# A transformer layer with a mixture of experts on one core: routing of the last batches, tables of blocks, the split of nine experts' weights, and fewer matmuls

### What does this kernel compute?

```
x = x + attention(layernorm(x))          # rope on q and k, causal softmax, product with Wo
t = layernorm(x)
scores = softmax(t @ Wg.T)               # 16 experts in 4 groups
gidx = top_k(max of each group, 2)       # other groups are masked
topi = top_k(masked scores, 4)
y = sum over the 4 experts e of scores[e] * (silu(t @ W1[e].T) * (t @ W3[e].T)) @ W2[e].T
z = (silu(t @ Ws1.T) * (t @ Ws3.T)) @ Ws2.T
out = x + y + z
```

### Which lines change?

It does this:
- **Routing.** The last three batches' `route` steps stand 0.15, 0.3 and 0.45 of a batch sooner in the order (`SOONER`).
- **Tables.** They become a stage `tables` of eight steps in the order, from 5.2 of the last batch on and not before the rank step 22 of route(15); they use banks 5 and 6. Each expert has at least one block. SP's zero fills are issued two ahead of the row loads, each on one of four semaphores; block j < 16 waits only for its own.
- **Experts.** Seven experts are split behind `attend`, each in two halves (ACT at steps 1 and 3 of five, DVE at 2 and 4, for 3 and 4 before). The other nine are 18 halves between the blocks 0 to 14 (`BETWEEN`); ACT's loop over the blocks takes each one step before DVE's, which is the same with `at == s` and `expert_lo`. `hidden(j)` waits for the experts up to j instead of all.
- **Fewer matmuls.** `attend` has one matmul for the two heads of a pair: 8 of 512 and 8 of 256 columns in a batch; values and Wo are permuted on the host to match. `shared` has three chunks of 128 (the last is padded with zeros): 9 matmuls in `down`, and one transpose for f=0, two for f=1. A block's `result` has five matmuls: chunk one of 112 rows with hi·hi, hi·lo, lo·hi; chunk two stacks the hi and lo parts of 64 rows on 128 partitions, once against the weights' hi and once against their lo. DVE therefore makes `up` in two pieces (the last 64 columns twice) and `upT_lo` in two subtractions of 128 columns.

```diff
+IA, IB = 112, 64
-NC_S = SI // IC
+NC_S = -(-SI // P)
+CHUNKS = ((0,), (1, 2))
+SOONER = {"route": [-0.15, -0.3, -0.45]}
-    runs = [[b + start, (end - start) / steps, stage, b, n]
+    runs = [[b + start + (SOONER[stage][b - B + 3] if stage in SOONER and b >= B - 3 else 0), (end - start) / steps, stage, b, n]
-    runs += [[0, 0.6 / 10, "load_wqkv", 0, 7], [0.1, 3.4 / 19, "setup", 0, 19],
+    runs += [[B - 1 + 5.2, 0.700 / 8, "tables", B - 1, 8], [0, 0.6 / 10, "load_wqkv", 0, 7], [0.1, 3.4 / 19, "setup", 0, 19],
...
-ON_ATTEND, ON_MIX = 9, 12
-EXPERT_STEPS = (5 * ON_ATTEND, 5 * ON_MIX, 5 * ON_MIX + 1)
+ON_ATTEND = 7
+EXPERT_STEPS = 5 * ON_ATTEND
+BETWEEN = [(h * (E - 1) // (2 * (E - ON_ATTEND)), ON_ATTEND + h // 2, h % 2) for h in range(2 * (E - ON_ATTEND))]
...
+            def zero_tail(x):
+                e.dma_start(rows_scr[bass.ds(tail_at[x], P), :], zero[:]).then_inc(d_tail[x % NTAIL], 16)
...
+                elif stage == "tables" and k == 2:
+                    find_tails()
+                    zero_tail(0)
+                    zero_tail(1)
...
-                w.wait_ge(d_tail, 16 * E)
+                if j < E:
+                    w.wait_ge(d_tail[j % NTAIL], 16 * (j // NTAIL + 1))
...
             for j in range(NBLK):
+                if j + 2 < E:
+                    zero_tail(j + 2)
                 load_rows(j)
+                for at, x, half in BETWEEN:
+                    if half and at + NXB + 1 == j and x + NST < E:
+                        load_expert(x + NST)
...
-                    width = S - kt * P
-                    for j in range(heads):
-                        h = 4 * g + first + j
+                    width = 2 * (S - kt * P)
+                    for j in range(heads // 2):
+                        h = 8 * (g // 2) + 2 * (g % 2) + first // 2 + j
                         ins = e.matmul(bank[SCORES[n % 2]][:, j * width:(j + 1) * width],
-                                       k_[0:MAXROW + 2, pair_of(h), kt * P:(kt + 1) * P], q[0:MAXROW + 2, h, kt * P:S],
+                                       k_[0:MAXROW + 2, pair_of(h), kt * P:(kt + 1) * P],
+                                       q[0:MAXROW + 2, h:h + 5:4, kt * P:S],
...
-                w.wait_ge(s_wexp, E)
+                w.wait_ge(s_wexp, 2 * min(j + 1, E))
...
-                product(ps[:, 0:D], lambda s, k: upT[j % 2][s][:, k, :],
-                        lambda m, k: weights(j, m, KT * SI + k * D, D, IC), NC_E).then_inc(s_y)
+                first = [weights(j, m, KT * SI, D, IA) for m in range(2)]
+                rest = [weights(j, m, KT * SI + D, D, P) for m in range(2)]
+                parts = ((hi[0:IA, 0, :], first[0]), (hi[0:IA, 0, :], first[1]), (lo[:], first[0]),
+                         (hi[:, 1, :], rest[0]), (hi[:, 1, :], rest[1]))
...
+                for at, x, half in BETWEEN:
+                    if max(at - 1, 0) == s:
+                        expert_hi(x, half)
...
-                e.tensor_tensor(up[j % 2][:], silu[:], bank[(2, 3)[j % 2]][:, I:SI], ALU.mult).then_inc(s_up)
+                e.tensor_tensor(up[j % 2][:, 0:I], silu[:], ps[:, I:SI], ALU.mult)
+                e.tensor_tensor(up[j % 2][:, I:I + IB], silu[:, IA:I], ps[:, I + IA:SI], ALU.mult).then_inc(s_up)
...
+                lo_of((hi[0:IA, 0, :], upT_lo[j % 2][:]), ps[0:IA, 0:P])
+                lo_of((hi[IB:P, 1, :], hi[IB:P, 1, :]), ps[IB:P, P:2 * P]).then_inc(s_upT)
```

More of the change, by code:

```diff
@@ L122, in plan @@
         if stage == "experts":
-            more = "attend" if k < EXPERT_STEPS[0] else "mix" if k < EXPERT_STEPS[1] else "shared"
-            if (more, B - 1) not in done:
+            if ("attend", B - 1) not in done:
                 continue
+        if stage == "tables" and k == 0 and ("ranks", B - 1) not in done:
+            continue
         if stage == "setup" and k == 1 and ("load_wqkv", 0) not in done:
@@ L135, in plan @@
         run[6] += 1
-        if run[6] == (n if stage != "experts" else EXPERT_STEPS[2]):
+        if stage == "route" and k == 22:
+            done.add(("ranks", b))
+        if run[6] == (n if stage != "experts" else EXPERT_STEPS):
             done.add((stage, b))
@@ L235, in layer_kernel @@
         stage_part.close()
-        hidT = [pair(f"hidT{i}", [IC, NC_S, P]) for i in range(TPB)]
+        hidT = [pair(f"hidT{i}", [P, NC_S, P]) for i in range(TPB)]
         xn2 = [sb1(f"xn2_{i}", [P, TPB, ROW], F32) for i in range(NXN)]
@@ L270, in layer_kernel @@
         silu = sb2("silu", [P, I], F32)
-        up = [sb2(f"up{i}", [P, I], F32) for i in range(2)]
-        upT = [pair(f"upT{i}", [IC, NC_E, P], part2) for i in range(2)]
+        up = [sb2(f"up{i}", [P, I + IB], F32) for i in range(2)]
+        upT = [sb2(f"upT{i}", [P, 2, P], F32R) for i in range(2)]
+        upT_lo = [sb2(f"upT_lo{i}", [IA, P], F32R) for i in range(2)]
         yb = [sb2(f"yb{i}", [P, D], F32) for i in range(NYB)]
@@ L280, in layer_kernel @@
         part3.close()
-        d_const, d_zero, d_stage, d_tail = (sem(f"d_{x}") for x in ("const", "zero", "stage", "tail"))
+        d_const, d_zero, d_stage = (sem(f"d_{x}") for x in ("const", "zero", "stage"))
+        d_tail = sems("d_tail", NTAIL)
         d_scr = sems("d_scr", 2)
@@ L501, in sync_program @@
                     load_experts(k)
-            w.wait_ge(s_tab, 1)
-            for x, reg in enumerate(load_registers(e, "tail", tail[0:1, 0:E])):
-                at = e.snap(reg, min_val=0, max_val=E * CAP - P)
-                e.dma_start(rows_scr[bass.ds(at, P), :], zero[:]).then_inc(d_tail, 16)
-            for x in range(min(ON_MIX + NST, E), E):
-                load_expert(x)
             def load_rows(j):
@@ L679, in turn_hid @@
                 w.wait_ge(s_hid[i], 2 * b + f + 1)
-                for c in range(2):
-                    ins = e.transpose(ps[0:IC, c * P:(c + 1) * P], hid[i][:, c * IC:(c + 1) * IC], ident[:])
+                w.wait_ge(s_pad, 2)
+                for n, c in enumerate(CHUNKS[f]):
+                    ins = e.transpose(ps[:, n * P:(n + 1) * P], hid[i][:, c * P:(c + 1) * P], ident[:])
                 ins.then_inc(s_hid_turned[i])
@@ L785, in turn_hidden @@
                 w.wait_ge(s_upT, j - 1)
-                w.wait_ge(s_exp, 4 * PASS * B)
-                for c in range(NC_E):
-                    ins = e.transpose(ps[0:IC, c * P:(c + 1) * P], up[j % 2][:, c * IC:(c + 1) * IC], ident[:])
-                ins.then_inc(s_up_turned)
+                w.wait_ge(s_tab, TAB_PICKS)
+                e.transpose(ps[:, 0:P], up[j % 2][:, 0:P], ident[:])
+                e.transpose(ps[:, P:2 * P], up[j % 2][:, IA:IA + 2 * IB], ident[:]).then_inc(s_up_turned)
             def result(j):
@@ L1373, in vector_program @@
                     hidden_lo(s - 2)
+                for at, x, half in BETWEEN:
+                    if at == s:
+                        expert_lo(x, half)
             for f in range(NF):
```

230 lines of the change are left out of this document (125 added, 105 removed).

### What did one profiled run look like?

The page is one execution under the profiler, slowest core; times in us unless marked ns, Lnnn a source line. Parts: engine busy times, 40 slices in busy tenths (PEclk is TensorE's granted clock), DMA queues, the critical chain, the costliest instruction groups (busy, mean ns, idle before and its releaser), DMA issues.

```text
span 951.9 us, 21706 instructions
## 1 busy us (share of the span) xinstructions
PE 801.8 (84%) x6599; PEld 738.6 (78%) x6630; DVE 689.5 (72%) x2256; ACT 484.4 (51%) x1220; POOL 519.5 (55%) x510
## 2 busy tenths in 40 slices
PE   3578999999999999999998731999999999999700
PEld 3467788888888888888887621999999999999700
DVE  4646778889898899889977864666666666666434
ACT  4244555555455554545546432666666666666400
POOL 4132334656556555656556464577777777777700
PEclk9778999999999999999999765999999999999955
DMA  3645664568655775566613567788888888878698
GB/s 128 167 120 150 179 181 123 173 194 229 152 182 177 209 196 163 179 179 193 171 53 128 198 237 233 125 133 131 128 129 129 132 133 128 130 130 132 73 360 349
DMA packets 111963, 157.92 MB, mean 166 GB/s; under 512 B 13067, under 2 KB 94955, under 8 KB 111851
## 3 DMA queue, kind: packets, MB, share of 16 engines
q1 hardware_dynamic: 83963, 115.48, 41.0%
q0 software_dynamic: 26736, 36.85, 24.6%
q10 hardware_dynamic: 1152, 4.19, 1.1%
HBM read 74.52 MB, written 81.43 MB: 164 GB/s over the span
## 4 chain that ended last, share of the span: by engine, by line
PE 61%; DVE 13%; DMA 7%; issue 6%; SPq 4%; POOL 4%; ACT 4%; POOLq 0%; DVEq 0%; ACTq 0%
PE bank L551 39%; PE bank L591 4%; PE bank L635 4%; PE bank L769 3%; PE bank L788 3%; PE bank L619 3%; DMA acc<-acc_scr 2%; SPq L532 2%; PE bank L595 2%; DVE stats L1044 2%; DVE rope_b L1075 2%; ACT probs L875 2%; POOL roped L1427 2%; POOL roped L1425 1%; DMA qk_scr<-ropeds_lo 1%
## 5 line engine op out<-in xcount | busy, mean ns | idle before, releaser
L1483 POOL DMA_INDIRECT acc_scr<-yb,token x143 | 222.2, 1554 | 97.6 <-DMA acc_scr<-yb,token 51.5
L1454 POOL DMA_INDIRECT rows_scr<-xn,rows_of x128 | 133.8, 1045 | 56.8 <-issue 30.8
L551 PE MATMUL bank<-wexp,xbT_hi 128*128 x572 | 151.7, 347 | 0.0
L1089 DVE TENSOR_REDUCE row_max<-bank 128x2 f32<-128x512 f32 (+1 forms) x192 | 128.5, 680 | 19.5 <-PE bank L595 18.2
L875 ACT ACTIVATE probs<-bank 128x512 f32<-128x512 f32 x192 | 110.4, 604 | 31.4 <-PE bank L635 31.1
L551 PE MATMUL bank<-wexp,upT_hi 88*128 x572 | 120.1, 302 | 0.1
L591 PE MATMUL bank<-kst,qst 112*128 112x256 f32 (+1 forms) x512 | 99.1, 299 | 20.0 <-DMA kst<-qk_scr 18.7
L1035 DVE TENSOR_TENSOR xbT_lo<-bank,xbT_hi 128x256 fp32r<-128x256 f32 x143 | 60.7, 424 | 64.6 <-ACT xbT_hi L990 64.6
L635 PE MATMUL bank<-qst,kst 114*128 114x256 f32 (+1 forms) x512 | 95.2, 299 | 13.9 <-ACT probs L875 13.0
L1434 POOL TENSOR_SCALAR_AFFINE_SELECT probs<-probs 128x1024 f32<-128x1024 f32 x64 | 69.9, 1092 | 64.8 <-ACT probs L875 63.7
L591 PEld LDWEIGHTS bank<-kst,qst 112*128 112x128 f32 x512 | 76.5, 199 | 27.8 <-DMA kst<-qk_scr 19.7
(11 more groups left out here) (196 smaller groups left out, 2255.4 us busy)
## 6 DMA issues: line engine op xcount, KB each, us to landing
xb<-rows_scr SPq DMA_DIRECT2D x143, 138.0 KB
qk_scr<-ropeds_hi SPq DMA_DIRECT2D x64, 256.0 KB, 2.5
qst<-qk_scr SPq DMA_DIRECT2D x64, 192.0 KB, 4.2
kst<-qk_scr SPq DMA_DIRECT2D x64, 192.0 KB, 4.2
acc<-acc_scr SPq DMA_DIRECT2D x24, 512.0 KB, 14.3
st<-in_wexp SPq DMA_DIRECT2D x16, 608.0 KB, 6.5
qk_scr<-ropeds_lo SPq DMA_DIRECT2D x32, 256.0 KB, 2.9
acc_scr<-zero SPq DMA_DIRECT2D x10, 768.0 KB, 5.7
```

The source lines that it names most:

```text
L551: ins = e.matmul(region, stationary(s, k), moving(m, k), start=(j == 0), stop=(j == n - 1), skip_group_check=True)
L1089: e.tensor_reduce(row_max[:, half, h:h + n, i], view, AX.X, ALU.max).then_inc(s_max)
L1454: e.indirect_dma_start(rows_scr[:, :], bass.IndirectOffsetOnAxis(ap=rows_of[b % 2][:, i, r:r + 1].bitcast(U32), axis=0), x2[:, i, :], None ...
L1483: e.indirect_dma_start(acc_scr[j % NACC][:, :], bass.IndirectOffsetOnAxis(ap=token[j % NW][:].bitcast(U32), axis=0), yb[j % NYB][:], None, ...
```

### How fast was the old version?

| | us |
|---|---|
| three runs, median (lowest to highest) | 958.29 (955.14 to 962.01) |
| profiled execution, its own time | 953.67 |
| its span, first to last instruction | 951.9 |
| mean granted TensorE clock of the profiled execution | 0.927 |
| busy: PE / DVE / POOL / ACT | 801.8 / 689.5 / 519.5 / 484.4 |

### What was expected?

PE was taken to bound the batches, with DVE close, and the blocks alone; the transition was a chain of waits. Batches -15, transition -15, early blocks +7, blocks -15 gave -38 from 958.3: 920 us, range 905 to 935.

### Faster or slower?

Faster: a run takes 3.3% less time than it did.

The changed kernel takes 925.6 us (median of four runs, 923.9 to 928.2), the kernel before beside it 956.7 us (955.0 to 962.0): ratio 0.967, 95% interval 0.962 to 0.972. The profiled execution took 926.8 us with a span of 924.9, 26.9 under that of before. The medians differ by 31.1: the profiled execution of before (953.7) lay 3.0 under the median of its kernel, that of the changed kernel 1.2 over.

The account below looks back on a forecast made before the run.

Parts of the forecast that it names:

- batches: Attention batches: fewer PE matmuls shorten 14 batches, -15 us in all, bounds -5 and -22.
- transition: From batches to blocks: sooner routing, fewer experts and fills off the wait start block 0 sooner, -15 us, bounds -20 and -8.
- early blocks: Blocks 0 to 14: half-expert work makes DVE the bound at 2.48 us a block, +7 us, between +4 and +15.
- blocks: Second product with five matmuls for six: 2.01 us a block instead of 2.12, -15 us, bounds -17 and 0.
- I take 1.1 us a batch: Batch period: of at most 1.5 us saved on PE's chain, 1.1 counted, DVE stopping the period near 28.
- the batches don't shorten: Rival on the batches: DVE's 27.3 of 30.4 us and the fixed order swallow PE's saving, batches -5, 930; chance 0.12.
- The two parts: Savings on a batch's chain: shared down product 0.71 us, merged score matmuls of two heads 0.7 us.
- hidden: Early blocks: loads of experts 11 to 15, issued some four blocks or 8 us ahead, cost no waiting.
- the signs of being wrong: POOL waiting for adds throughout and yb for a buffer, rope_a's wait growing, or PE's clock dropping in early blocks.
- The other side: Rival on the blocks: POOL falls behind early and never catches up; at 2.4 us a block, 976; chance 0.03.
- The adds do not bind: Against the rival that three accumulators allow one add in 2.10 us, blocks giving 3 not 15, 932; chance 0.12.
- The scatters' stretching: Early blocks: DVE subtractions lengthen adds from 1.85 to about 2.6 us; six result buffers absorb it, nothing added.

Follow-up runs that it names:

- Experiment 4: The changed kernel with row maxima taken over half of the columns, cutting DVE's work: one run, 910.3 us.
- Experiment 10: The changed kernel with four chunks of 88 in the shared experts' down product again: 924.3 us, ratio 0.964 to the kernel before.
- experiment 1: The kernel before with only the score matmuls of two heads merged into one: 952.6 us, ratio 0.988.
- experiment 8: The changed kernel with one score matmul for each head again: 939.4 us, ratio 0.975 to the kernel before.
- experiment 2: The kernel before with only three chunks of 128 in the shared experts' down product: 957.5 us, ratio 0.995.
- experiment 3: The kernel before with only five matmuls for six in a block's second product: 945.1 us, ratio 0.982.
- second trace of before: The kernel before, unchanged, run and traced again on another chip: 957.9 us, ratio 1.001.
- experiments 5 to 8: Four runs on one chip beside the kernel before; the first is the changed kernel again, unchanged: 928.9 us, ratio 0.964.
- Experiment 6: The changed kernel with all 16 zero fills issued in the tables' step, each row load waiting for all of them: 932.2 us, ratio 0.967 to the kernel before.
- 11: The changed kernel with route of the last three batches at its old places in the order: 930.1 us, ratio 0.970 to the kernel before.
- experiment 7: The changed kernel with nine experts split behind attention instead of seven: 926.4 us, ratio 0.961 to the kernel before.
- 12: The changed kernel with nine experts behind attention and four zero fills ahead of the row loads: 923.0 us, ratio 0.964 to the kernel before.

### Why was the prediction right or wrong?

Forecast 920.0, range 905 to 935, measured 925.6. The forecast was -38 from 958.3; the kernel before took 956.7 beside the changed one, so the change is -31.1, 7 us short. Step by step, the predicted terms against the table above (early blocks against 2.00 us each; the late blocks over all 142 intervals):

| term | predicted | measured |
|---|---|---|
| batches | -15 (-5 to -22) | -5.4; by the medians some -9.6 (estimate) |
| transition | -15 | -14.9 |
| early blocks | +7 (+4 to +15) | +9.3, and +0.4 before the first result |
| blocks | -15 (0 to -17) | -16.8 |
| final sums | 0 | +0.6 |

**The batches: the step that failed** is "I take 1.1 us a batch". The steady batches gave 0.28 (30.43 to 30.15, the period that the rival "the batches don't shorten" had, at 0.12). From the first rows_of to the eleventh it is 3.7 us, 0.9 of them in the first interval. The matmuls did become fewer. PE's timeline in a batch of the changed kernel, two heads' pairs of 256 columns and the group behind them:
```profile
224.23 0.51 PE L654 MATMUL bank<-qst,kst 114*128 114x256 f32 x2 [0.60 <-issue]
224.57 0.56 PE L610 MATMUL bank<-kst,qst 112*128 112x128 f32 x4
```
From start to start that is 0.34 us, for 0.50 with four of 128 columns: 0.16 saved for the 0.26 of the forecast. The forecast had set a group that starts after a wait (0.50) against matmuls in a row (0.12 each); the first after the wait takes 0.22 us to the next start with 256 columns, 0.16 with 128. The larger error is elsewhere. The 1.5 us held only "as long as the chain stays", and it did not stay: it now runs over DVE for 8.7 us at a stretch. The period stopped at 30.15, not near 28. DVE has 27.3 to 27.4 us busy in both kernels and does not follow its order without gaps, and PE's savings turned into PE's waits. I had read rope_a's wait of 1.2 us for PE as slack that the change would take up. It did fall, in the like batch of the changed kernel, to
```profile
DVE rope_a L1107 <- PE bank L570: 1.0, 1, 1.0
```
so it gave up 0.2, for the 1.1 that the prediction took. Experiment 4 shows that DVE's instructions hold the period: with less of them, and nothing else changed, it falls by 1.4. Experiment 10 shows that their sum is not the whole of it.

The two parts did not do the same. Experiments 1 and 8 give the pairs 1.1 to 1.2% with or without the rest, and 2 gives the down product 0.5% alone, 10 nothing beside the pairs. The prediction had the down product at 0.71 us a batch and the pairs at 0.7 on the chain. The pairs' 1.2%, some 10 us, is more than that, and more than the first traces' 0.28 us a batch; DVE as a limit doesn't explain it. The timelines show one reason: kernels with the `attend` of before have batches of 30.4 and of about 31.0 us. Ten batches take 304.5 and 304.8 us in its two traces, 305.2 in experiment 1, but 307.1 in 2 and 309.2 in 3, which have the same `attend` as before. In the changed kernel they take 300.8 and 302.5, and without the pairs (8) 307.2. So the pairs may also make the slower kind of batch rarer; with one trace for each kernel, and 304.5 and 304.8 without them in the kernel before, that isn't shown. What makes a batch slow was not found: in the one of experiment 3 that is shown below, DVE's row maxima and ACT's exponentials were both late, with no releaser in the trace. The rest of the 11.4 us of experiment 8 lies in the first batch (4.5) and after the eleventh (2.3). The first batch is a place that the forecast left out: 5.6 us are won before the first rows_of (163.99 to 158.42) and 3.7 in the ten batches, and 3.9 are given back between the eleventh and the end of attention, where the two traces of before themselves differ by 5.4. The sum is the -5.4 of the table. In the second trace of before that last stretch is 52.5 us, in the changed kernel's two 51.0 and 51.1, so nothing is given back against it. By the medians the batches come out at about -9.6, as above, and on the chip of experiments 5 to 8 (964.1 for 928.9) at about -12, an estimate too: short of the forecast, but not by as much as the first pair of traces says.

**The transition: right, and nearly by its steps.** With the batches' -5.4 the prediction puts rows_of(15) at 554.6 and block 0 at 570.6; they are at 556.8 and 570.8. The scatters of 14 ended at 555.9, so POOL waited for rows_of(15) and not the other way round, and the eight scatters took 9.9 us with none stretched (10.2 forecast). The landing of the last was overestimated: from its start to block 0's rows the prediction had 3.84 + 2.3 = 6.1 us, the trace has 4.9. The errors cancel: that the sum came out within 0.2 us is luck. Experiment 6 shows that the issue of the fills and the wait for its own alone are together what took the 5.32 us wait away, 11 that the sooner routing gives 2.5 us up to rows_of and 3.5 behind it, in the traces; by the medians alone it is not clear.

**The early blocks: DVE's pace right, the loads wrong.** DVE's 2.48 a block was forecast, 2.45 is its pace with one half, 3.2 with two, and experiment 6, where nothing else comes in between, has 37.3 us for the 15 x 2.48 = 37.2 of the forecast. The 2.1 us above that in the changed kernel belong to a step that the prediction called "hidden": "The loads of experts 11 to 15 are issued some four blocks ahead of their use, 8 us and more". In the trace ACT needed experts 12, 13 and 14 some 5.4, 6.2 and 7.3 us after their issue, and they took 6.1, up to 8.4, and up to 7.9, with the DMA share at 1.09 (window 590 to 600). The 4.75 us of the earlier trace rows that this was held against was the wait for a load with no adds beside it. In the changed kernel's second trace ACT waits 3.5 us for loads and the 15 blocks take 38.7; in experiments 6, 7 and 12 it waits for none, and no block is longer than its halves make it. Of the signs of being wrong, one came true: PE's granted clock did drop in the early blocks (0.67 from 600 to 605), right after such a wait; in the second trace it did not. The other side (the adds never catch up) did not come about: six buffers were enough.

**The blocks: right.** 2.01 was taken, 2.00 came, and experiment 3 shows it alone. The adds do not bind, as POOL's waits for them from 600 to 890 us in the changed kernel show:
```profile
POOL acc_scr L1534 <- DMA acc_scr<-yb,token: 35.7, 76, 1.2
```
for 50.4 us and 86 times.

**The scatters' stretching.** POOL's timeline of the adds:
```profile
580.99 2.17 POOL L1534 DMA_INDIRECT acc_scr<-yb,token  x1 [14.11 <-ACT yb L1039]
583.46 2.11 POOL L1534 DMA_INDIRECT acc_scr<-yb,token  x1 [0.30 <-issue]
...
588.31 1.55 POOL L1534 DMA_INDIRECT acc_scr<-yb,token  x1 [0.31 <-issue]
...
594.15 1.92 POOL L1534 DMA_INDIRECT acc_scr<-yb,token  x1 [1.23 <-DMA acc_scr<-yb,token]
```
Adds were expected to be stretched like the scatters, from 1.85 to about 2.6 from one to the next. The Trainium skill ("SBUF — State Buffer", Who interferes with whom) has it that tensor_tensor holds up no descriptor writing, and calls the reason inferred. By that the adds would have stayed at 1.85. They did not: of the adds above, the two at 580.99 and 583.46 began 0.11 and 0.13 us into DVE's subtraction of half an expert (580.88, and 583.33 in the chain above) and took 2.17 and 2.11 us; the one at 594.15, 0.30 us into the next, took 1.92; the one at 588.31, begun before the next subtraction, took 1.55. What an add takes over 1.55 is a little less than what is left of the subtraction's 0.79 us when it begins (0.62 of 0.68 for the first). The same section also says that tensor_tensor with both inputs in SBUF, as here, contends with GpSimd's reads; so the trace may speak against the sentence on descriptors or only fit this one, since it doesn't show which part of the add waits. The starts stand 2.45 apart, which is DVE's pace, so it cost nothing by itself.

### What carries over to other kernels?

When PE and the next engine are both near the period, do not book a saving on PE in full: here 1.5 us off the chain became 0.28 in the steady batch. Test it by cutting the other engine's work, as one run with half a reduction did here, and test each part in both directions, since the parts did not add up (the pairs gave 1.1 to 1.2% either way, the down product 0.5% alone and nothing beside them). Compare stages from more than one trace: the same code ended attention 8 us apart. A fill that one block needs is best waited for by that block alone; sent all at once and all waited for, the fills were again what block 0 waited for. Spread work over the blocks by the second engine's pace (here 2.45 us with one half, 3.2 with two, for 2.00), and give a load the time that it takes when the queues are full, up to 8.4 us here for 4.0 alone. Where a chain row names a releaser, see in the code whether the instruction waits for it.

### What did the runs show of the hardware that was not expected?

- An expert's load takes 6.1 to 8.4 us in the early blocks of the changed kernel (DMA share 1.09 from 590 to 600 us), and 4.0 at the end of attention.
- An add that the next one on its accumulator waits for lands 7.13 us after its start in experiment 7 and 7.81 in experiment 6 (DMA share 1.00 and 0.98 meanwhile; in 6 no fill was left), 3.84 alone.
- DVE and POOL are each slower beside the other: the one-hot tensor_tensor takes 1.05 us beside POOL's affine select and 0.29 without it; the add takes 2.17 us begun 0.11 us into a subtraction, 1.92 begun 0.30 into it, 1.55 begun before it.
- The same `attend` code ran in batches of 30.4 and of 31.0 us, in different executions and within one (experiment 2), with TensorE's clock granted in full (window of one such batch in experiment 3):
```profile
286.38:317.31 30.93, 29.64 (x272) 26.43 (x273) 27.41 (x85) 16.09 (x39) 17.53 (x21) 1.00 0.57 179
```
